# Full-precision TensorE work gathered into five slots of a step, later outputs, later queries, another drain order

**Trace summary.** One profiled execution on the slowest core, in us unless ns is written; L12 is line 12 of the kernel. 1 busy time (PEld: TensorE's weight loads), 2 busy tenths in 40 slices (PEclk: granted clock), 3 DMA queues, 4 the chain that ended last, 5 costly groups with the idle time before them and its releaser, 6 DMA issues.

```text
span 692.5 us, 11061 instructions
## 1 busy us (share of the span) xinstructions
PE 651.3 (94%) x3215; PEld 442.8 (64%) x3215; DVE 545.6 (79%) x1209; ACT 468.2 (68%) x1008; POOL 435.6 (63%) x390
## 2 busy tenths in 40 slices
PE   7967999999999999999999999999999999978795
PEld 3555666666767676767666766766666766554674
DVE  1578688888888888888888888888888887857574
ACT  1357768685958586868686777778685858473623
POOL 1024968687776868695959595959676777203650
PEclk9989999999999999999999999999999999999999
DMA  8446748465666656474737483748474646740003
GB/s 302 126 109 183 181 119 194 134 168 163 154 176 145 185 132 186 121 206 116 204 104 212 102 217 95 182 125 191 122 184 147 168 129 170 213 112 16 1 1 121
DMA packets 91514, 102.37 MB, mean 148 GB/s; under 512 B 13888, under 2 KB 74688, under 8 KB 91200
## 3 DMA queue, kind: packets, MB, share of 16 engines
q1 hardware_dynamic: 85696, 93.81, 50.8%
q10 hardware_dynamic: 5760, 7.87, 3.9%
HBM read 35.83 MB, written 2.23 MB: 55 GB/s over the span
## 4 chain that ended last, share of the span: by engine, by line
PE 60%; POOL 10%; ACT 8%; DVE 7%; DMA 6%; issue 5%; SPq 3%; ACTq 0%; POOLq 0%; DVEq 0%
PE bank_ps L606 14%; PE bank_ps L583 9%; PE bank_ps L585 7%; PE bank_ps L587 7%; DMA swp<-raw 3%; POOL swp L1068 3%; POOL raw L1072 3%; POOL raw L1069 3%; PE bank_ps L629 2%; PE bank_ps L723 2%; SPq L451 2%; PE bank_ps L630 2%; PE bank_ps L631 2%; ACT far_sb L901 2%; PE bank_ps L564 2%
## 5 line engine op out<-in xcount | busy, mean ns | idle before, releaser
L1196 DVE CUSTOM_DVE_ANT_0 bank_ps<-bank_ps,maskrow 128x128 f32<-128x128 f32 (+7 forms) x256 | 194.9, 762 | 81.7 <-PE bank_ps L587 80.1
L901 ACT ACTIVATE far_sb<-bank_ps,low_col 128x1024 f32<-128x1024 f32 (+3 forms) x128 | 121.8, 951 | 94.3 <-DVE low_col L1196 94.2
L606 PE MATMUL bank_ps<-turned,values 128*64 128x512 f32 (+3 forms) x768 | 142.3, 500 | 2.0 <-ACT turned L917 2.0
L583 PE MATMUL bank_ps<-key_hi,q_hi 128*128 128x512 f32 (+5 forms) x384 | 124.5, 378 | 13.2 <-ACT far_sb L901 5.1
L1214 DVE STREAM_TRANSPOSE far_sb<-far_sb 128x1024 f32<-128x1024 f32 (+3 forms) x124 | 127.8, 1040 | 0.5
L583 PEld LDWEIGHTS bank_ps<-key_hi,q_hi 128*128 128x128 f32 x384 | 66.8, 190 | 84.5 <-issue 55.9
L1068 POOL TENSOR_TENSOR swp<-swp,cos_sin 64x512 f32<-64x512 f32 x60 | 77.0, 1284 | 56.9 <-DMA swp<-raw 51.9
L585 PE MATMUL bank_ps<-key_lo,q_hi 128*128 128x512 f32 (+5 forms) x384 | 111.5, 345 | 0.0
L587 PE MATMUL bank_ps<-key_hi,q_lo 128*128 128x512 f32 (+5 forms) x384 | 111.0, 343 | 0.0
L1079 POOL TENSOR_TENSOR q_lo<-raw,q_hi 128x512 fp32r<-128x512 f32 x60 | 76.6, 1287 | 53.5 <-ACT q_hi L856 52.3
L606 PEld LDWEIGHTS bank_ps<-turned,values 128*64 128x64 f32 x768 | 48.5, 136 | 68.0 <-issue 61.2
(11 more groups left out here) (166 smaller groups left out, 1089.4 us busy)
## 6 DMA issues: line engine op xcount, KB each, us to landing
turned<-far_sb SPq DMA_DIRECT2D x192, 128.0 KB, 2.9
turned<-far_sb SPq DMA_DIRECT2D x180, 96.0 KB, 2.2
turned<-far_first SPq DMA_DIRECT2D x192, 56.0 KB, 2.0
qw_sb<-in_qw SPq DMA_DIRECT2D x16, 576.0 KB, 4.2
ow_sb<-in_ow SPq DMA_DIRECT2D x16, 576.0 KB, 6.1
att<-inv_rows SPq DMA_DIRECT2D x64, 128.0 KB, 3.3
swp<-raw ACTq DMA_DIRECT2D x120, 64.0 KB, 2.5
y<-in_x SPq DMA_DIRECT2D x1, 2048.0 KB, 12.3
```

The lines of the kernel that those rows point to most:

```text
L583: pe.matmul(o, q_hi[:, h, qs], key_hi[:, h, keys], start=True, stop=False)
L606: mm = pe.matmul(bank_ps[R * h:R * h + R, ATT_BANK, s:], values[:, j, :], turned_keys(c, h, j), start=(j == 0), stop=(j == 4 * c + 3))
L901: act.activation(o, scores, ACT.Exp, scale=-1.0, bias=low_col[:, u:u + 1], accum_out=sum_col[:, u // 8, column(u):column(u) + 1]).then_inc ...
L1196: dve.tensor_tensor_reduce(out=o, in0=o, in1=maskrow[:, S - width(u):], scale=-SCALE, scalar=BIG, op0=ALU.add, op1=ALU.min, accum_out=low_ ...
```

**Old kernel.**

- time, median of 3: 691.6 us (690.96 to 691.74)
- profiled execution: 694.35 us, span 692.5 us
- granted TensorE clock, mean: 0.988
- PE busy: 651.3 us, 94%
- DVE busy: 545.6 us, 79%
- ACT busy: 468.2 us, 68%
- POOL busy: 435.6 us, 63%

**Computes.**

```python
# 32 heads, 1024 tokens, D 512, latent query 192, latent key/value 64
c_q = hidden_states @ w_q_down
q_nope, q_rope = c_q @ w_q_up_nope, rope(c_q @ w_q_up_rope)
c_kv = hidden_states @ w_kv_down
k_rope = rope(hidden_states @ w_k_rope)
q_lat = einsum('bhsd,hdr->bhsr', q_nope, w_uk)
scores = (q_lat @ c_kv.T + q_rope @ k_rope.T) / sqrt(192)      # causal
out_lat = softmax(scores) @ c_kv
out = einsum('bhsr,hdr->bhsd', out_lat, w_uv)
x = layernorm(x + out.reshape(b, s, H * DV) @ w_out)
# then a dense 512x512 layer with bias and 8 rank-16 adapters, top 2 by a router softmax
x = layernorm(x + x @ W_base.T + b_base + adapters(x))
```

**Modification.** The turning of units 0 and 1 moves to slot 3, with m; that of units 2 and 3 to slot 5, with n. Attend of half 0 is all in slot 0, and that of half 1 in slots 9 and 11. Outputs 5, 6 and 7 of a pair run in slots 1, 2 and 4 of the step after (jobs p_5, p_6, p_7), the others in slots 8, 14 and 15. The first queries of the next pair go from slots 4 and 5 to slots 6 and 7. ScalarE and VectorE follow with their parts. The drain copies x1 two tiles earlier and has base(0) between the downs and base(3) ahead of the wait for the adapter weights.

```diff
 def turned_in(g, u):
-    return (g, u - LAG) if u >= LAG else (g - 1, u - LAG + UNITS)
+    if g < PAIRS and u in (3, 5):
+        return [u - 3, u - 2]
+    n = u - LAG if g < PAIRS else u - LAG + UNITS
+    return [n] if g >= PAIRS - 1 and n >= LAST_FAR else []
...
+def outputs_in(g, u):
+    if g + 1 < PAIRS:
+        return {8: (0,), 14: (1, 2), 15: (3, 4)}.get(u, ())
+    return {8: (0,), 12: (1,), 13: (2, 3), 15: (4, 5, 6, 7)}.get(u, ())
...
                 if u == 0 and old:
                     start_attend0(g - 1)
-                    attend(g - 1, 0, 0, 2)
-                if u == 1 and old:
-                    attend(g - 1, 0, 2, 4)
-                if u == 2 and nxt:
+                    attend(g - 1, 0, 0, 4)
+                if u in (1, 2, 4) and g >= 2:
+                    output(g - 2, {1: 5, 2: 6, 4: 7}[u], g)
+                if u == 3 and nxt:
                     fuse_q(g + 1, g)
-                if u == 3 and old:
+                if u == 5 and old:
                     fuse_out(g - 1, g)
-                if u in (4, 5) and nxt:
-                    query(g + 1, 0, u - 4, g)
-                if u == 6 and old:
-                    output(g - 1, 0, g)
-                if u == 7 and old:
-                    output(g - 1, 1, g)
-                if u == 8 and old:
-                    output(g - 1, 2, g)
+                if u in (6, 7) and nxt:
+                    query(g + 1, 0, u - 6, g)
                 if u == 9 and old:
                     start_attend1(g - 1, g)
-                    attend(g - 1, 1, 0, 2)
-                if u == 10 and old:
-                    attend(g - 1, 1, 2, 4)
+                    attend(g - 1, 1, 0, 4)
                 if u == 11 and old:
                     attend(g - 1, 1, 4, 8)
                 if u in (12, 13) and nxt:
                     query(g + 1, 1, u - 12, g)
-                if u == 13 and not nxt:
+                if u == 14 and not nxt:
                     start_attend0(g)
-                    attend(g, 0, 0, 2)
-                if u == 14 and not nxt:
-                    attend(g, 0, 2, 4)
-                if u == 14 and old:
-                    output(g - 1, 3, g)
-                if u == 15 and old:
-                    for i in range(4, T):
+                    attend(g, 0, 0, 4)
+                if old:
+                    for i in outputs_in(g, u):
                         output(g - 1, i, g)
...
-            for i in range(T):
-                down(i)
-                if i + 2 < T:
-                    turn_x1(i + 2)
-            for i in range(3):
+            down(0)
+            turn_x1(2)
+            down(1)
+            turn_x1(3)
+            down(2)
+            down(3)
+            turn_x1(4)
+            base(0)
+            turn_x1(5)
+            down(4)
+            turn_x1(6)
+            down(5)
+            turn_x1(7)
+            down(6)
+            down(7)
+            for i in range(1, 4):
                 base(i)
...
             pe.wait_ge(w_lo_set, 3)
-            base(3)
-            for i in range(4):
+            base(4)
+            for i in range(5):
                 lora_up(i)
-            for i in range(4, T):
+            for i in range(5, T):
                 base(i)
                 lora_up(i)
...
                 if u == 2 and old:
+                    round_attended(g - 1, 0)
                     round_query(g, 1, 1)
-                if u == 3 and old:
-                    round_attended(g - 1, 0)
+                if u == 3 and nxt:
+                    latent_weights(g + 1, g)
+                if u == 5 and old:
                     round_n(g - 1, g)
...
+                if u == 9:
+                    for a in range(4):
+                        keep_first(g, a)
...
                 if i == 3:
                     round_attended(PAIRS - 1, 1)
+                    copy_x1(0)
+                    copy_x1(1)
                 if i >= 4:
-                    copy_x1(i - 4)
-            for i in range(T - 4, T):
+                    copy_x1(i - 2)
+            for i in range(T - 2, T):
                 copy_x1(i)
...
+                if u == 2 and g >= 2:
+                    add_output(g - 2, 5, g)
+                    add_output(g - 2, 6, g)
+                if u == 4 and nxt:
+                    latent_weights(g + 1, g)
+                if u == 4 and g >= 2:
+                    add_output(g - 2, 7, g)
```

More of the change, by code:

```diff
@@ L79, in turned_in, with output_job @@
 def turned_in(g, u):
-    return (g, u - LAG) if u >= LAG else (g - 1, u - LAG + UNITS)
+    if g < PAIRS and u in (3, 5):
+        return [u - 3, u - 2]
+    n = u - LAG if g < PAIRS else u - LAG + UNITS
+    return [n] if g >= PAIRS - 1 and n >= LAST_FAR else []
 def slot_jobs(g, u):
-    pair, unit = turned_in(g, u)
-    names = [f"t{unit}_{c}" for c in range(pieces(unit))] if pair >= 0 and not far(pair, unit) else []
+    names = [f"t{unit}_{c}" for unit in turned_in(g, u) for c in range(pieces(unit))]
     nxt, old = g + 1 < PAIRS, g >= 1
     if g == 0:
-        names += {0: ["A_1"], 1: ["B_1"], 3: ["v_0", "v_1"]}.get(u, [])
-    names += ["m"] * (u == 2 and nxt) + ["n"] * (u == 3 and old)
+        names += {0: ["A_1"], 1: ["B_1"], 4: ["v_0", "v_1"]}.get(u, [])
+    if g >= 2:
+        names += {1: ["p_5"], 2: ["p_6"], 4: ["p_7"]}.get(u, [])
+    names += ["m"] * (u == 3 and nxt) + ["n"] * (u == 5 and old)
     if nxt:
-        names += {4: ["a_0"], 5: ["b_0"], 12: ["a_1"], 13: ["b_1"]}.get(u, [])
+        names += {6: ["a_0"], 7: ["b_0"], 12: ["a_1"], 13: ["b_1"]}.get(u, [])
     if old:
-        names += {6: ["o_0"], 7: ["o_1"], 8: ["o_2"], 14: ["o_3"], 15: ["o_4", "o_5", "o_6", "o_7"]}.get(u, [])
+        names += [f"o_{i}" for i in outputs_in(g, u)]
     return names
+def outputs_in(g, u):
+    if g + 1 < PAIRS:
+        return {8: (0,), 14: (1, 2), 15: (3, 4)}.get(u, ())
+    return {8: (0,), 12: (1,), 13: (2, 3), 15: (4, 5, 6, 7)}.get(u, ())
 def query_job(n, c, h):
     return f"{('AB' if n == 0 and c == 1 else 'ab')[h]}_{c}"
+def output_job(n, i, g):
+    return f"{'p' if n == g - 2 else 'o'}_{i}"
 def evictor(name):
@@ L121, in plan @@
         else:
-            names = [n for u in range(LAG) for n in slot_jobs(g, u) if n[0] == "t"] + ["n"] + [f"o_{i}" for i in range(T)]
+            names = ["n"] + [n for u in range(LAG) for n in slot_jobs(g, u) if n[0] == "t"] + [f"o_{i}" for i in range(T)]
         for name in names:
@@ L153, in turned_at @@
 def turned_at(pair, unit):
-    return done_at(pair if unit < UNITS - LAG else pair + 1, f"t{unit}_{pieces(unit) - 1}")
+    return done_at(pair, f"t{unit}_{pieces(unit) - 1}")
 def build(nc, xT, xres, wq_down, wk, qw, ow, tables, ident, ident16, mask16, rank_tab, ffn_w, bias, out):
@@ L590, in turn @@
             def turn(g, u):
[L591 to L600, removed]
+                for unit in turned_in(g, u):
+                    pe.wait_ge(exped, UNITS * min(g, PAIRS - 1) + unit + 1)
+                    for c in range(pieces(unit)):
+                        o = open_job(g, f"t{unit}_{c}")
+                        for j in blocks(unit, c):
+                            mm = pe.transpose(o[:, (j - 4 * c) * P:(j - 4 * c + 1) * P],
+                                              probs(unit)[:, j * P:(j + 1) * P], id32[:, :])
+                        mm.then_inc(job_done, 1)
             def attend(n, c, lo, hi):
@@ L626, in output @@
                     pe.wait_ge(exped, END)
-                o = open_job(g, f"o_{i}")
+                o = open_job(g, output_job(n, i, g))
                 a, b = att_hi[:, i * P:(i + 1) * P], att_lo[:, i * P:(i + 1) * P]
@@ L674, in filler @@
                     query(0, 1, u, 0)
-                if g == 0 and u == 3:
+                if g == 0 and u == 4:
                     value_rows(0)
@@ L745, in _ @@
                     filler(g, u)
+            fuse_out(PAIRS - 1, PAIRS)
             turn(PAIRS, 0)
             turn(PAIRS, 1)
-            fuse_out(PAIRS - 1, PAIRS)
             for i in range(4):
@@ L871, in put_down @@
             def put_down(g, u):
[L873 to L882, removed]
+                for unit in turned_in(g, u):
+                    if unit == 0 and g >= 1:
+                        act.wait_ge(att_done, 2 * g - 1)
+                    if unit == 12:
+                        act.wait_ge(att_done, 2 * PAIRS - 2)
+                    o = job(g, f"t{unit}_0")
+                    n = len(blocks(unit, 0))
+                    act.activation(turned(unit, 0), laid(o[:, 0:n * P], n), ACT.Copy).then_inc(act_freed, 1)
             def exponentials(g, u):
@@ L938, in extra @@
                     round_query(g, 1, 0)
-                if u == 2 and nxt:
-                    latent_weights(g + 1, g)
                 if g == 0 and u == 2:
@@ L943, in extra @@
                 if u == 2 and old:
+                    round_attended(g - 1, 0)
                     round_query(g, 1, 1)
-                if u == 3 and old:
-                    round_attended(g - 1, 0)
```

(73 more changed lines are left out.)

**After the run.** Slower: a run takes 0.58% more time than it did.

| | before | after |
|---|---|---|
| time, median of 5 | 691.74 us (690.96 to 693.9) | 696.5 us (695.1 to 698.05) |
| ratio to before | 1 | 1.0058, 95% interval 1.0036 to 1.0079 |
| span of the profiled execution | 692.5 us | 693.3 us |
| its granted TensorE clock | 0.988 | 0.991 |
| PE busy | 651.3 us | 639.0 us |

The kernel became 0.6% slower. The profiled execution of after is the fastest of its five (695.1 us), and that of before took 694.35 us, more than any of the five in the table, so the two spans lie nearer than the medians.

What follows compares the result with a forecast made beforehand. TensorE, busy 94% of the span, was taken to bound the kernel, a step costing the sum of its slots. 691.6 - 18 (visits) + 9 (waits) - 5 (drain) was given as about 679, taken as 678 us; range 667 to 688.

Steps and rivals of the forecast that it cites:

- The saving: Steady step on TensorE: nine visits to float32 work become five, 0.3 us each, 1.2 us a step, 18 us over 15.
- The waits: Slots 0 to 5: TensorE waits for ScalarE's queue behind POOL's query and for VectorE's banks, 0.6 us a step, 9 us.
- The way named for the other side: Every step: later queries, bunched evictions make exp 2 us late; 30 us waits against 23 saved, 698 us; slower 0.06.
- The drain: Kernel's end: earlier x1 copies and moved bases take 2.8 us off the end, some 2 off the chain: 5 us.

Runs made afterwards that it cites:

- All three moves of ScalarE and VectorE together: Kernel after with VectorE's turning of units 11 and 12 later, ScalarE's fourth kept copy behind unit 1's exponential, late rounding behind evictions: 686.9 us, ratio 0.9902.

**Why the prediction was wrong.**

Predicted were 678 us (667 to 688) and a 90% chance of faster; measured were 696.5 us, 0.6% slower than before. (The terms 691.6 - 18 + 9 - 5 give 677.6 us, not the 679 written beside them; it changes nothing.)

**Main cause.** The steady step went from 36.15 to 36.89 us although TensorE had less to do in it, because a step hangs on a loop that TensorE's work is only part of, and the change put more of TensorE's work behind one of its links. The loop is: the turning DMA of the second-half query, POOL's two rotations (7.9 us), ScalarE's rounding of the result, and what stands behind this rounding. The kernel before already went that way (its chain, start, us, what):

```profile
330.02 1.27 POOL raw L1072
331.31 0.64 ACT q_hi L856
...
331.99 0.43 POOL st L1051
...
332.52 0.47 PE bank_ps L564
```

There the rounding led to POOL's part of the next query's weights and to the query of slot 4; the first turned unit and the weights out of m were taken ahead of it. With turning and m in slot 3 both come behind it, ScalarE's queue being in order. In the trace of after it waits 0.77 us for POOL until 335.58 us, the turned units are evicted at 336.12, and TensorE's next output follows at 336.43. Shown by one move: with this rounding alone put behind the evictions and m's weights the kernel took 688.2 us against 693.5 for the kernel before on the same chip, ratio 0.9915 where after had 1.0058, and the step fell to 36.3 us.

It is the largest piece and not the only one. VectorE, which feeds the loop ahead of the DMA, also counts: the rotations start 1.6 us ahead of slot 0 in before, with it in after, and 0.5 us ahead when attend is spread out again. With VectorE's turning of two units put back to its old order in the kernel after, the ratio was 0.9996, and with attend spread out again 1.0001. All three moves of ScalarE and VectorE together gave 0.9902, hardly more than the rounding alone.

**The saving (4 visits to full-precision work fewer, 0.3 us each, 1.2 us): there, but smaller.** For attend the price is right. TensorE's busy time in five steady steps:

| | length | PE busy | busy per step |
|---|---|---|---|
| before | 180.86 us | 179.90 us | 35.98 us |
| after | 184.44 us | 177.15 us | 35.43 us |
| after, attend spread out again | 184.00 us | 180.53 us | 36.11 us |

Two attend visits more cost 0.68 us, 0.34 each. The other two visits, for turning alone in slots 4 and 5 of before, cost about 0.1 us each by starts: the first pass behind them takes 0.30 and 0.32 instead of 0.23 us. By starts the step of after without its waits is 34.8 us, 1.3 us less than the whole step of before, but 0.9 us of short waits lie in the latter; some 0.8 us of work is what was saved (an estimate). With three waits removed at once by another order of ScalarE and VectorE, the same count gave 34.9 us.

**The waits (0.6 us a step, 9 us in all): the step that failed.** Named rightly were the rounding that waits for POOL, the evictions and the weights behind it, and the banks that VectorE has to free; they are 1.0 us by starts. Missing was the wait of 1.12 us for the exponential of unit 1, which comes behind three of ScalarE's copies of turned probabilities, 1.06 us each. Together 2.1 us a step instead of 0.6. Behind the size lies a wrong picture: "TensorE bounds the kernel, so a step costs the sum of its slots". TensorE's 94% busy time and few waits did not show that the others had room; only 60% of the chain of work of the kernel before lay on TensorE. With attend alone gathered in the kernel before, some 0.6 us of work less, a step grew by 0.3 us and the kernel took 699.0 against 693.3 us (ratio 1.0068). And with attend spread out again in the kernel after, 0.7 us of work more, a step was 36.8 us, no longer than the 36.9 of after.

The way named for the other side, exponentials late by 2 us a step with the late queries and bunched evictions as the reason, 698 us, has the right size. Its second reason holds: the evictions are half of the waits. For its first there is no sign: the queries of slots 6 and 7 stand in the chain of after only as TensorE's own work, and nothing in it waits for their results. No run moved them back alone.

The Trainium skill, page "Perfetto Trace Analysis", section "Identifying the Most-Contended Engine", says that TensorE's busy share is no good measure of how near it is to its limit, as pipelined instructions look smaller in the trace. Here the share misled too, though not for that reason: TensorE's busy time fell by 12.3 us (94 to 92%) and the kernel took 4.8 us longer.

**The drain (5 us): right.** Put into the kernel before alone, it took 686.2 against 693.3 us (ratio 0.9885, 0.9842 to 0.9927), and 5.3 us less from the last attend group to the end: 2.8 us for the base that runs between the downs, the rest for an earlier last down (2.7 us by starts). In after only 3.2 us arrived: TensorE waited 0.6 us longer ahead of the last four outputs, and its clock was then granted at 0.82 and 0.73.

**What the sum left out.** The last step, which has no queries ahead of it and turns its own units, became 4.1 us shorter up to the last attend group.

In us of the two traces: 8.1 lost up to the last step, 4.1 and 3.2 given back, 0.8 left; the medians differ by 4.8, as the profiled execution of before took 2.6 us more than the median of its kernel and that of after 1.4 us less. With attend left gathered and the late outputs put back into slot 15 the kernel became slower still (ratio 1.0158 to before), so these were a gain and not a part of the loss.

**What to carry to other kernels.**

An engine that is busy 94% of the time and shows no waits may still be paced by a loop over the others: before work is taken from it, follow one value round the whole step (here query, DMA, POOL, ScalarE, bank, TensorE) and add up what the loop costs without that engine's fillers. When work moves to a later slot, look in the in-order queue of each engine that serves it for an instruction that waits for a fourth engine, and keep the served work ahead of that. A large group of filler can starve the engine that is fed between the groups (VectorE idle for 2.29 us behind one of 3.65 us), so look first whether the chain from one score to the next but one is still covered.

**What the runs showed of the hardware.**

A visit to full-precision attend work between split-operand matmuls costs about 0.33 us. By starts, two attend groups (x8 each in the timeline) took 1.65 and 0.81 us, and one group of the same matmuls (x16) 2.30 us: 0.16 us. Going in costs 0.10 us (the group starts 0.21 us after a 128-column pass, where 0.11 is normal) and coming out 0.06 us (the first score pass takes 0.17 us instead of 0.11). Busy time says the same: 0.68 us a step for two visits.

Short waits can stand ahead of a fall of TensorE's clock. With the fourth of ScalarE's copies moved behind the exponential of unit 1, TensorE waited 0.35, 0.30 and 0.43 us between 300.6 and 303.6 us, and the granted clock then went from 1.00 to 0.50, that is from 2.4 to 1.2 GHz (stretches of that kernel: length, busy us of PE, PEld, DVE, ACT and POOL with counts, granted clock, DMA share, GB/s):

```profile
302.00:303.60 1.60, 1.21 (x9) 0.88 (x8) 0.36 (x1) 0.82 (x4) 1.38 (x3) 1.00 0.63 152
303.60:305.20 1.60, 1.57 (x4) 1.28 (x5) 0.80 (x4) 1.50 (x7) 1.52 (x3) 0.52 0.69 159
305.20:307.00 1.80, 1.80 (x8) 1.39 (x6) 1.44 (x6) 0.30 (x1) 1.80 (x3) 0.50 0.64 152
```

Such a step took 37.9 instead of 36.9 us, and half of the steps were such. The waits alone do not decide it: the next step had 0.32, 0.30 and 0.46 us in the same places and stayed at 1.00. The Trainium skill, page "TensorE: Matmul & The Clock Gate", section "Part 1: The HAM clock gate", says that TensorE's clock has two levels only, half and full, and that idle time brings the half one. The trace agrees on the levels, with 0.50 and 1.00 in these rows; on idle time it shows the waits ahead of the fall, and the same waits without one. Executions of the kernel after had mean clocks of 0.991 (695.1 us) down to 0.983 (698.05 us).
